# Windowed attention and ternary FFN: the load order of Wo and Wv, the bank of the second composition, and when the mask caps are built

## What was changed

ACT's issues of Wo and Wv now wait until the first half of batch 0's x has landed. The second composition writes to `up_bank[0][1]` in place of `d_bank[0]`; it is issued ahead of the wait for the low part of M, and ACT and DVE read it from the new bank. On POOL, batch 1's inverse deviation (`inv_std1(1)`) comes ahead of building the mask caps and the bf16 identities, where it came after them.

```diff
@@ tensor engine
             turn(0, XT, xn1, xn1_ready)
             pe.wait_ge(wo_turned, 1)
             pe.wait_ge(wv_loaded, 16)
+            compose(up_bank[0][1], lambda c: wat[:, 2 * KD + c, :], lambda c: woT[:, c, :])
             pe.wait_ge(comp_done, 1)
-            compose(d_bank[0], lambda c: wat[:, 2 * KD + c, :], lambda c: woT[:, c, :])
             z_products(0)
@@ scalar engine
             act.dma_start(xblk(0, 2, 2).rearrange("p (j d) -> p j d", j=2), x_dram[:, 0, 2:4]).then_inc(x_loaded, 16)
+
+            act.wait_ge(x0_half_loaded, 16)
             act.dma_start(wo_n[:, :, :], w_o.rearrange("(c p) d -> p c d", p=P)).then_inc(wo_loaded, 16)
@@
             act.wait_ge(comp_full, 3)
-            act.activation(wvo_hi[:, :, :].rearrange("p k d -> p (k d)"), d_bank[0][:, :], ACT.Copy).then_inc(comp_hi, 1)
+            act.activation(wvo_hi[:, :, :].rearrange("p k d -> p (k d)"), up_bank[0][1][:, :], ACT.Copy).then_inc(comp_hi, 1)
@@ vector engine
             dve.wait_ge(comp_hi, 2)
-            dve.tensor_tensor(wvo_lo[:, :, :].rearrange("p k d -> p (k d)"), d_bank[0][:, :],
+            dve.tensor_tensor(wvo_lo[:, :, :].rearrange("p k d -> p (k d)"), up_bank[0][1][:, :],
@@ gpsimd
             for h in range(2):
                 inv_std(h, mv1, mv1_ready, 2 * h + 2, veps1, veps1_ready, rstd1, rstd1_ready, slice(2 * h, 2 * h + 2))
+            inv_std1(1)
             pool.memset(cap01[:, :, :, :], BIG).then_inc(zeroed, 1)
             pool.memset(cap23[:, :, :], BIG).then_inc(zeroed, 1)
...
             pool.tensor_scalar(nident_bf[:, :], ident[:, :], -1.0, None, ALU.mult).then_inc(consts_ready, 1)
-            inv_std1(1)
             at_low(0)
```

## What the kernel has to compute

```python
x = L0_attn_x                                   # (8, 512, 256)
h = layernorm(x)
q, k, v = split(h @ w_attn.T, 3)                # w_attn (768, 256); q is divided by 128
# blocks of 128 tokens; each block sees itself and the one before
keep = (ti >= tj) & (ti <= tj + 128) & (tj != -1)
sim  = where(keep, q @ k.T, 0)
x = x + (square(relu(sim)) @ v) @ w_o.T
def quantize(w):
    gamma = mean(abs(w))
    return clip(round(w / (gamma + 1e-8)), -1, 1)
h = layernorm(x)
hidden = sigmoid(h @ quantize(w1).T) * (h @ quantize(w2).T)     # (704, 256) each
x = x + hidden @ quantize(w3).T
```

## Where the time went without the edit

| | |
|---|---|
| median of 3 runs | 238.5 us (238.48 to 238.62) |
| profiled execution | 240.1 us, span 238.4 us |
| PE (TensorE matmul) busy | 230.6 us, 97% |
| DVE busy | 183.4 us, 77% |
| ACT busy | 127.2 us, 53% |
| POOL busy | 122.7 us, 51% |
| HBM read and written | 7.41 MB and 4.19 MB |

### Profiler output for the unedited kernel

One profiled execution on the slowest core, in us unless ns is written; L12 is line 12 of the kernel. 1 busy time (PEld: TensorE's weight loads), 2 busy tenths in 40 slices (PEclk: granted clock), 3 DMA queues, 4 the chain that ended last, 5 costly groups with the idle time before them and its releaser, 6 DMA issues.

```text
span 238.4 us, 4591 instructions
## 1 busy us (share of the span) xinstructions
PE 230.6 (97%) x1506; PEld 188.4 (79%) x1506; DVE 183.4 (77%) x387; ACT 127.2 (53%) x226; POOL 122.7 (51%) x141
## 2 busy tenths in 40 slices
PE   7899998999799999999999999999999999999994
PEld 7789798897797589777987699768977699769573
DVE  3489988699997987898797888798789845674353
ACT  2285837743456555457454644656545736355460
POOL 2720865868535754368226742476435804466350
PEclk9999999999999999999999999999999999999999
DMA  6975340000305021240306030421215040200202
GB/s 227 342 233 179 107 159 3 1 3 1 88 3 145 32 61 30 41 135 0 88 0 176 0 88 0 99 77 34 54 23 153 3 88 0 91 3 0 88 3 88
DMA packets 17646, 17.55 MB, mean 74 GB/s; under 512 B 1120, under 2 KB 17376, under 8 KB 17632
## 3 DMA queue, kind: packets, MB, share of 16 engines
q1 hardware_dynamic: 16816, 16.58, 24.7%
q10 hardware_dynamic: 816, 0.79, 1.0%
HBM read 7.41 MB, written 4.19 MB: 49 GB/s over the span
## 4 chain that ended last, share of the span: by engine, by line
PE 83%; DVE 9%; DMA 2%; POOL 2%; issue 2%; ACT 1%; SPq 0%; DVEq 0%
PE a_bank L337 32%; PE up L421 30%; PE d_bank L444 16%; DVE xn L786 2%; PE d_bank L467 2%; DMA wat<-in_L_attn_w_attn_dram 2%; DVE z_lo L792 1%; DVE hid L896 1%; DVE above L936 1%; PE a_bank L328 1%; DVE below L936 1%; POOL at_lo L1082 1%; DVE stats L767 1%; POOL hid_lo L1075 1%; DVE turned L800 1%
## 5 line engine op out<-in xcount | busy, mean ns | idle before, releaser
L1075 POOL TENSOR_TENSOR hid_lo<-hid,hid_hi 128x512 f16<-128x512 f32 x39 | 52.7, 1359 | 32.5 <-ACT hid_hi L641 32.2
L421 PE MATMUL up<-x2T_hi,w12T 128*128 128x512 f32 x176 | 54.1, 425 | 0.6 <-ACT w12T L655 0.6
L896 DVE TENSOR_TENSOR hid<-up,gate 128x512 f32<-128x512 f32 (+1 forms) x48 | 32.6, 679 | 22.8 <-ACT gate L631 16.9
L421 PE MATMUL up<-x2T_lo,w12T 128*128 128x512 f16 (+1 forms) x176 | 46.6, 383 | 0.0
L631 ACT ACTIVATE gate<-up 128x512 f32<-128x512 f32 x40 | 23.9, 597 | 35.3 <-PE up L421 35.3
L421 PEld LDWEIGHTS up<-x2T_hi,w12T 128*128 128x128 f32 x176 | 31.9, 189 | 8.5 <-ACT w12T L655 0.8
L1082 POOL TENSOR_TENSOR at_lo<-sc_sq,at_hi 128x512 fp32r<-128x512 f32 (+1 forms) x16 | 19.2, 1221 | 33.4 <-ACT at_hi L623 33.3
L786 DVE TENSOR_SCALAR xn<-xs,mv,rstd 128x256 f32<-128x256 f32 (+1 forms) x64 | 34.3, 633 | 2.3 <-POOL rstd L1060 1.9
L641 ACT ACTIVATE hid_hi<-hid 128x512 fp32r<-128x512 f32 x40 | 25.2, 629 | 13.6 <-DVE hid L896 12.7
L421 PEld LDWEIGHTS up<-x2T_lo,w12T 128*128 128x128 f16 (+1 forms) x176 | 15.8, 109 | 20.5 <-issue 11.3
L444 PE MATMUL d_bank<-w3T,hid_hi 128*128 128x256 f32 x160 | 27.8, 293 | 0.0
(11 more groups left out here) (135 smaller groups left out, 528.7 us busy)
## 6 DMA issues: line engine op xcount, KB each, us to landing
xs<-in_L_attn_x_dram SPq DMA_DIRECT2D x7, 512.0 KB, 3.5
out_dram<-xs SPq DMA_DIRECT2D x7, 512.0 KB, 3.0
w_n<-turned SPq DMA_DIRECT2D x24, 128.0 KB, 2.6
wat<-turned SPq DMA_DIRECT2D x20, 128.0 KB, 2.7
w_n<-in_L_ffn_w_dram SPq DMA_DIRECT2D x2, 640.0 KB, 6.0
w_n<-in_L_ffn_w_dram SPq DMA_DIRECT2D x1, 704.0 KB, 8.2
wat<-in_L_attn_w_attn_dram SPq DMA_DIRECT2D x1, 512.0 KB, 5.4
out_dram<-xs SPq DMA_DIRECT2D x2, 256.0 KB, 2.1
```

Source lines behind the costliest of these rows:

```text
L421: last = pe.matmul(up_bank[n % 2][g][:, :], w[:, k, c, :], part[:, k, :], start=(lows == 0 and k == 0), stop=(lows == 1 and k == KD - 1))
L896: dve.tensor_tensor(hid[rows, n % 2, :], up_bank[n % 2][1 if n < HC else 0][rows, :], gate[rows, n % 2, :], ALU.mult).then_inc(hid_ready, 1)
L1075: pool.tensor_tensor(o, i, h.bitcast(F32), ALU.subtract).then_inc(hid_lo_ready, 1)
```

## Expected

The first 38 us were taken as a chain of short dependent steps, then TensorE nearly always busy. 238.5 - 1.3 (start) + 0.6 (caps) = 237.8 us, or 237.0 with early full rate and Wo in time; 237.5 taken, range 236.6 to 238.7.

## On the chip

New time over old: 0.9971, so close to no change.

The kernel after the change takes 238.22 us (median of 22 runs, 237.94 to 239.1), the kernel before 238.74 us (22 runs, 238.36 to 240.41). The ratio is 0.9971 with a 95% interval of 0.9957 to 0.9985: faster by 0.3%. The profiled execution of the kernel after took 238.12 us, with a span of 236.3 us.

The account below looks back on a forecast made before the run.

Parts of the forecast that it names:

- The composition starts at 5.87 us: TensorE's start: Wq and Wk land 1.4 us earlier, about 5.3 us, so the first composition follows the warm-up: minus 0.86 us.
- The full rate may come earlier, worth up to 1.8 us: First composition on TensorE: without the pause, full rate may come during its eight passes (3.78 us before), up to 1.8 us more.
- Wo comes at 8 to 9 us and takes some back: TensorE's start: waiting for the later Wo, expected at 8 to 9 us, reduces the full-rate gain; no separate size given.
- where 1.3 us were counted: Start of batch 0's z products: total gain of 1.3 us expected; 0.8 if the full rate comes as late as before.
- The separate bank saves nothing: Second composition's new bank: no saving by itself, because woT, the transposed Wo, was the last release.
- The caps beside batch 1's normalisation cost 0.6 us: POOL's caps overlap DVE's batch 1 normalisation by about 1.7 us: plus 0.8 us on DVE, 0.6 reaching batch 0's scores and masks.
- which I had said has slack: Batch 0's normalisation on DVE: gets faster, but has slack; no gain in time counted for it.
- The way to a slower kernel: Start: clock no earlier, Wo and Wv after 10.5 us, all four normalisations double: 239.2 us; chance of slower 0.13.

## Afterwards

### Why the prediction had the sign right and the size wrong

The forecast was 237.5 us from 238.5, within 236.6 to 238.7. The time came out as 238.22 us: faster, but by 0.5 us of median (0.4 against the kernel before at its usual 238.6) where 1.0 was forecast.

**The main cause of the measured gain is that Wq and Wk no longer share the DMA engines with Wo and Wv.** They landed at 5.7 us in place of 6.7. With the wait ahead of the loads of Wo and Wv alone the kernel took 238.32 us, ratio 0.9971, as the whole change does (238.22 us, ratio 0.9971). The gain has two parts. The first composition starts at 5.79 us, right behind the warm-up products, and not after a pause of 0.86 us; that is worth 0.3 to 0.4 us of median. And without the pause the half rate of the warm-up no longer holds on through the whole first composition: none of the 22 executions after was above 239.1 us, where 24 of 90 executions of the kernel before took about 240.2 us. Both profiles of such executions have that composition at half rate (3.78 and 3.65 us). With 12 warm-up products in place of 10, which shortens the pause to 0.48 us and leaves the loads alone, the composition took 1.99 us and none of 12 runs was above 238.9 us; with ten products and the loads reordered alone none was above 238.7. No profile caught the kernel before at 238.6 us itself; the twelve-product kernel, at 238.74 us, stands for it.

Step by step:

- **The composition starts at 5.87 us.** Right: 5.79 in the profile after (modelled ends of the warm-up products differ by so much). But Wq and Wk landed at 5.7 us, 1.0 us earlier, and not at 5.3, 1.4 us earlier: the margin was 0.1 us and not 0.6.
- **The full rate may come earlier, worth up to 1.8 us.** The mechanism is right: the eight passes took 2.00 us in place of 3.78. The step that failed is what it was subtracted from. The 3.78 us were read from an execution of 240.1 us, and subtracted, in part, from a median of 238.5 us that did not hold them: three quarters of the executions before lie 1.6 us lower, and it follows from the kernel with 12 warm-up products, though no trace of the kernel before shows it, that they already had the full rate there. The profile's page gave it away: a span of 238.4 us in an execution of 240.1 us, while the median of the timed ones was 238.5. Against the kernel with 12 warm-up products, the profile after gains 236.9 - 236.3 = 0.6 us and not 2.1.
- **Wo comes at 8 to 9 us and takes some back.** Wrong load. Wo landed at 6.9 us and TensorE did not wait for it at all (its transposes ran at 7.62 us). It waited 0.88 us for Wv, one issue later on the same queue, which landed at 9.9 us, and DVE waited 1.08 us for batch 1's x. That x lands at 11.77 us in the profile after; with 12 warm-up products and the old load order DVE begins the same statistics at 11.90 us without a pause, so on DVE there was only 0.1 us to be gained there, and 0.37 us by the first low part of z (14.59 to 14.22). Against the kernel with 12 warm-up products, the first composition starts 1.27 us earlier and the second 0.59: 1.27 less the 0.88 of waiting for Wv, plus the 0.20 that the kernel before waited for the shared bank. Neither wait was in the sum. With the one for batch 1's x taken away the kernel took 238.53 us, no gain; with both taken away 237.85 us. At the start of batch 0's z products, where 1.3 us were counted, the kernel after is 0.6 us ahead of the one with 12 warm-up products (11.59 against 12.17 us).
- **The separate bank saves nothing.** Right in the outcome: the load order alone took 238.32 us, and load order and bank with the caps early 238.37, side by side. The reason given, that the transposed Wo was the last release, is wrong. In the trace that it was read from, the transposed Wo was ready at 11.75 us, the low part of M, which reads the shared bank, at 11.87, and TensorE was busy with other transposes until 11.98. In the kernel with 12 warm-up products TensorE waits 0.20 us for that low part of M. The wait is hidden now by the one for Wv.
- **The caps beside batch 1's normalisation cost 0.6 us.** Wrong. The four blocks took 1.67 us against 1.37, so 0.3 us longer where 0.8 was expected, and putting the caps back early gave 238.37 us, which is no faster. The slowing was read from a normalisation beside POOL's memsets; late, it is mostly the selects and the casts that run beside it. And with the caps early TensorE waited 0.16 us for batch 0's second half, which I had said has slack; this wait was off the chain of its profile.
- **The way to a slower kernel** (late Wo and Wv, late full rate, all normalisations doubled) asked for three things. Of these only Wv came late, at 9.9 us and not after 10.5, and TensorE waited 0.9 us for it.

Two errors of opposite sign were in the sum: 0.6 us for the caps where the runs show no price, and a gain of 1.3 us or more where 0.4 to 0.5 was to be had. The range of 236.6 to 238.7 held because it was wide, not because the terms were right.

### What to carry to other kernels

- Before a trace is used for a sum, compare the time of its own execution with the timed ones. Here it lay 1.6 us over the median, and the excess was one row: eight passes in 3.78 us that elsewhere take 1.97.
- Putting a load later is not free of charge even when its first reader is late: write down for each later load (here Wo, Wv, W1 and the next x) when it is read. Here Wq and Wk landed 1.0 us earlier and Wv 2.5 us later (9.9 us in place of 7.4), and TensorE waited for it.
- A warm-up ahead of the first products should last until their data has landed. Where the full rate has not come by its end, the half rate can hold on through the first products: here the pause of 0.9 us went with that in some executions, and one of 0.48 us behind a longer warm-up in none of 12.

### What the runs showed of the hardware that was not expected

- With a pause of about 0.9 us in TensorE between the warm-up and the first composition, 24 of 90 executions were 1.6 us longer, and in both profiles of such executions the half rate was still in force behind the pause: in the first a pass of 256 columns took 3.78/8 = 0.47 us, at the 1.2 GHz level, against 0.25 us at 2.4 GHz, for all eight passes, from 6.73 to 10.5 us. The profile's granted clock reads 1.00 for these stretches as well, so the level is read from the passes. In the five traces with Wq and Wk loaded first, TensorE was busy from 1.23 us without a pause (in one with 0.25 us), and the rise fell at the end of the warm-up or inside the composition: the same eight passes took 2.00 and 1.99 us in two, 2.58, 2.67 and 2.78 us in the three others. The Trainium skill, page "TensorE: Matmul & The Clock Gate", section on the HAM clock gate, says that the moment of the rise varies from run to run, because the hardware's look at the activity is not aligned with the start of the kernel. The traces agree.
- In the five traces with the new load order, Wv's 256 KB took 5.6 to 5.9 us from issue to landing while the engines were full, longer than the 4.4 to 4.6 us of the 512 KB of Wq and Wk issued before them. The Trainium skill, page "DMA: Bandwidth & Descriptors", section "Queues, rings and completion order", says that each DMA engine takes turns between the queues that have work. That fits Wv sharing with W1 and batch 1's x, though no run here took the other queue away.
- One normalisation block (128x256 f32) took 0.41 us alone and up to 0.94 us beside POOL's memset, but at most 0.61 us in the profile after, beside POOL's selects and casts. The Trainium skill, page "GPSIMD Engine Reference", section "Specifications", says that GpSimd shares its SBUF interfaces with VectorE, with contention when VectorE's instruction is in a two-port mode or has two inputs in SBUF. The runs agree that there is contention, and its size went with what POOL ran; in which mode these normalisations run, no run here shows.
